# Feed-forward down product: high and low halves of the last chunk in one tile, two products instead of three

**Trace summary.** How to read it: one execution, slowest core, us unless ns; L and a number is a source line. 1 busy time by engine, 2 the same in 40 slices (tenths; PEclk the granted TensorE clock), 3 DMA queues, 4 the chain that set the end, 5 groups by cost and what they waited for, 6 DMA issues and landing times. The chain is left out here.

```text
span 816.6 us, 18538 instructions
## 1 busy us (share of the span) xinstructions
PE 746.1 (91%) x6480; PEld 617.2 (76%) x6480; DVE 602.5 (74%) x1281; ACT 446.7 (55%) x896; POOL 462.8 (57%) x532
## 2 busy tenths in 40 slices
PE   3899999877999999997899998999999998799998
PEld 2688887666877878776788886777777877688887
DVE  3356767557999999998744646899999999566543
ACT  2333444315777776775434434777777777444332
POOL 3423433247998998992033515898998996022030
PEclk9899999987999999999999999999999999999999
DMA  8100000200000000000300020000000000000000
GB/s 300 65 16 16 14 13 0 80 32 1 5 6 4 6 5 5 7 6 7 109 1 0 0 110 1 1 8 4 6 6 3 6 7 5 9 15 13 26 26 26
DMA packets 12592, 19.85 MB, mean 24 GB/s; under 512 B 928, under 2 KB 11648, under 8 KB 11904
## 3 DMA queue, kind: packets, MB, share of 16 engines
q1 hardware_dynamic: 12544, 19.21, 6.8%
HBM read 15.03 MB, written 2.10 MB: 21 GB/s over the span
## 5 line engine op out<-in xcount | busy, mean ns | idle before, releaser
L1517 POOL TENSOR_TENSOR rnorm<-ss,neg_half 128x8 f32<-128x8 f32 x64 | 107.1, 1673 | 6.2 <-POOL ss L1514 1.8
L449 PE MATMUL bank<-att_hi,hT_hi 128*128 128x512 f32 x188 | 84.9, 451 | 5.0 <-DVE hT_lo L1072 4.9
L922 ACT ACTIVATE squares<-bank 128x512 f32<-128x512 f32 x62 | 37.1, 598 | 75.3 <-PE bank L451 75.3
L1524 POOL TENSOR_TENSOR qk<-qk_a,qk_b 128x512 f32<-128x512 f32 x60 | 77.0, 1284 | 0.0
L451 PE MATMUL bank<-att_hi,hT_lo 128*128 128x512 f32 x188 | 76.2, 405 | 0.0
L450 PE MATMUL bank<-att_lo,hT_hi 128*128 128x512 f32 x188 | 76.0, 404 | 0.0
L856 ACT ACTIVATE x_E<-bank_set 128x1024 f32<-128x1024 f32 x32 | 31.0, 1022 | 80.2 <-PE bank_set L536 80.2
L1125 DVE TENSOR_REDUCE x_nm<-bank_set 128x8 bf16<-128x1024 f32 x32 | 37.7, 1219 | 43.2 <-PE bank_set L520 43.2
L1530 POOL TENSOR_TENSOR qk<-qk,rnorm 128x512 f32<-128x512 f32 x64 | 66.9, 1045 | 2.9
L1072 DVE TENSOR_TENSOR qm_lo<-bank,qm_hi 64x256 fp32r<-64x256 f32 x128 | 53.6, 419 | 13.8 <-ACT k_hi L851 12.9
L449 PE MATMUL bank_set<-ffn_hi,u_hi 128*128 128x256 f32 x192 | 60.6, 316 | 0.7 <-DVE u_lo L1072 0.7
(11 more groups left out here) (168 smaller groups left out, 2610.8 us busy)
## 6 DMA issues: line engine op xcount, KB each, us to landing
stage<-in_wffn SPq DMA_DIRECT2D x2, 2176.0 KB, 8.8
stage<-in_watt SPq DMA_DIRECT2D x2, 2048.0 KB, 10.6
ctx_sb<-in_ctx SPq DMA_DIRECT2D x8, 256.0 KB, 2.9
out<-y_all SPq DMA_DIRECT2D x8, 256.0 KB, 2.1
y_shift<-y_all SPq DMA_DIRECT2D x32, 63.5 KB
x_all<-in_x SPq DMA_DIRECT2D x1, 1792.0 KB, 11.3
wx_sb<-in_wx SPq DMA_DIRECT2D x1, 1024.0 KB, 7.3
select_sb<-in_select SPq DMA_DIRECT2D x1, 384.0 KB, 6.2
```

The source lines that it names most:

```text
L449: nc.tensor.matmul(out_ap, l_hi, r_hi, start=first, stop=False)
L1517: nc.gpsimd.tensor_tensor(rnorm[:, n, :], ss[:, n, :], neg_half[:, 0:H], ALU.pow).then_inc(g.rnorm_ready, 1)
L1524: nc.gpsimd.tensor_tensor(qk[a.slot][:, n, :], qk_a[:, n, :], qk_b[:, n, :], ALU.add).then_inc(g.qk_sum, 1)
```

**Timings so far.**

| what | value |
|---|---|
| time, median of 3 runs | 819.79 us (818.99 to 822.7) |
| the profiled execution's own time | 818.33 us |
| its span in the profile | 816.6 us |
| TensorE matmuls | 746.1 us busy, 91% of the span, 6480 instructions |
| TensorE weight loads | 617.2 us, 76% |
| VectorE | 602.5 us, 74% |
| GpSimd | 462.8 us, 57% |
| ScalarE | 446.7 us, 55% |
| mean granted TensorE clock | 0.983 of full speed |
| down products, high by high | 192 of them, 60.6 us busy, mean 316 ns |

**Computes.**

```python
def _layer(x, wqkv, qs, ksc, wo, lg, lb, w1, b1, w2, b2):
    ...
    x = x + o @ wo
    h = shift_token(x)
    mu = h.mean(-1, keepdims=True)
    var = h.var(-1, keepdims=True)
    h = (h - mu) / jnp.sqrt(var + 1e-05) * lg + lb
    h = h @ w1 + b1
    a, g = jnp.split(h, 2, axis=-1)
    h = a * jax.nn.gelu(g, approximate=False)
    x = x + h @ w2 + b2
    return x
...
x = x + _L0_xattn_ref(_layernorm(x, axis=-1), ctx_1024, ctx_1024, ...)
x = x + _L0_ffn_ref(_layernorm(x, axis=-1), L0_ffn_wqkv, ...)
```

**Modification.** The sixth chunk's high and low halves no longer stand in `u_hi` and `u_lo` but in one tile, `u_end`: the high half in rows 0 to 63, the low half in rows 64 to 127. The host repeats the tail rows of w2 in rows 64 to 105 of its last chunk. One product over 128 rows with the high part of w2 then gives high by high plus low by high, and one over 64 rows with the low part of w2 gives high by low.

```diff
--- before.py
+++ after.py
@@ -336,7 +336,8 @@
     zf_hi, zf_lo = (sf(n, [P, C2, GT * P], f32r) for n in ("zf_hi", "zf_lo"))
     gel = [sf(f"gel{i}", [P, GT * P]) for i in range(2)]
     u32 = [sf(f"u32{i}", [P, GT * P]) for i in range(2)]
-    u_hi, u_lo = (sf(n, [P, MFULL + 1, GT * P], f32r) for n in ("u_hi", "u_lo"))
+    u_hi, u_lo = (sf(n, [P, MFULL, GT * P], f32r) for n in ("u_hi", "u_lo"))
+    u_end = sf("u_end", [P, GT * P], f32r)
     held_f.close()
 
     bank = [held.enter_context(nc.psum_tensor(f"bank{i}", [P, 512], fp32))[:, :] for i in range(4)]
@@ -794,10 +795,15 @@
                 for m in chunks:
                     if (i, t) == (0, 0):
                         pe.wait_ge(g.u_lo_ready, gr * (MFULL + 1) + (m + 1))
-                    rows = slice(0, P if m < MFULL else 64)
                     cols = slice((2 * i + t) * P, (2 * i + t + 1) * P)
-                    last = split_product(bank[6 + i][:, t * D:(t + 1) * D], u_hi[rows, m, cols], u_lo[rows, m, cols],
-                                         w2_part(ffn_hi, m)[rows, :], w2_part(ffn_lo, m)[rows, :], m == 0, m == MFULL)
+                    to = bank[6 + i][:, t * D:(t + 1) * D]
+                    if m < MFULL:
+                        last = split_product(to, u_hi[:, m, cols], u_lo[:, m, cols],
+                                             w2_part(ffn_hi, m), w2_part(ffn_lo, m), m == 0, False)
+                    else:
+
+                        nc.tensor.matmul(to, u_end[:, cols], w2_part(ffn_hi, m), start=False, stop=False)
+                        last = nc.tensor.matmul(to, u_end[0:64, cols], w2_part(ffn_lo, m)[0:64, :], start=False, stop=True)
                 return last
 
             if i == 0:
@@ -1026,8 +1032,10 @@
             act.wait_ge(g.u_ready, gr * (MFULL + 1) + (m + 1))
             if m == 0:
                 wait(act, g.ffn_out_ready, gr * 2 + FIRST)
-            rows = slice(0, P if m < MFULL else TAIL)
-            copy(u_hi[rows, m, :], u32[m % 2][rows, :]).then_inc(g.u_hi_ready, 1)
+            if m < MFULL:
+                copy(u_hi[:, m, :], u32[m % 2][:, :]).then_inc(g.u_hi_ready, 1)
+            else:
+                copy(u_end[0:TAIL, :], u32[m % 2][0:TAIL, :]).then_inc(g.u_hi_ready, 1)
 
         def ffn_group(gr, l):
             for m in range(MFULL + 1):
@@ -1384,13 +1392,15 @@
             dve.wait_ge(g.u_hi_ready, gr * (MFULL + 1) + (m + 1))
             if m == 0:
                 wait(dve, g.ffn_out_ready, gr * 2 + FIRST)
-            rows = slice(0, P if m < MFULL else TAIL)
-            sub(u_lo[rows, m, :], u32[m % 2][rows, :], f(u_hi[rows, m, :])).then_inc(g.u_lo_ready, 1)
+            if m < MFULL:
+                sub(u_lo[:, m, :], u32[m % 2][:, :], f(u_hi[:, m, :])).then_inc(g.u_lo_ready, 1)
+            else:
+                sub(u_end[64:64 + TAIL, :], u32[m % 2][0:TAIL, :], f(u_end[0:TAIL, :])).then_inc(g.u_lo_ready, 1)
 
         def ffn_bias_rows():
 
-            nc.vector.memset(f(u_hi[32:64, MFULL, :]), 1.0)
-            nc.vector.memset(f(u_lo[32:64, MFULL, :]), 0.0)
+            nc.vector.memset(f(u_end[32:64, :]), 1.0)
+            nc.vector.memset(f(u_end[96:P, :]), 0.0)
 
         def ffn_residual(gr, n, l, halves=range(2)):
             if l == DEPTH - 1:
@@ -1662,6 +1672,7 @@
         out = np.zeros(((MFULL + 1) * P, D), w.dtype)
         out[:HID] = w
         out[HID] = bias
+        out[MFULL * P + 64:MFULL * P + 64 + TAIL] = w[MFULL * P:]
         return out
 
     wffn = np.stack([np.concatenate([rows_to_partitions(chunked(a["L0_ffn_w1"][l]).reshape(D, NM * P)),
```

**Outcome.** About level: a run takes 0.47% less time than it did.

| what | before | after |
|---|---|---|
| time, median of 16 runs each | 820.58 us (818.52 to 823.32) | 816.86 us (814.08 to 818.61) |
| ratio, 95% interval | | 0.9953 (0.9939 to 0.9966) |
| span of the profiled execution | 816.6 us | 816.4 us |
| TensorE matmuls | 6480, 746.1 us busy | 6448, 743.0 us busy |

The kernel became faster by 0.47%, which is 3.9 us of 820.58 (2.8 to 5.0 by the interval). The forecast was 816.0 us.

A forecast was written before the change was run, and what follows sets the result against it. The prediction took TensorE to bound the feed-forward stage; 32 removed products at a pitch of 0.12 us gave 3.8 us saved, with both row-count switches kept. It forecast 816.0 us, range 812.5 to 818.8.

The forecast's parts named there:

- nearly all that is saved on TensorE moves the stage's end: Feed-forward stage: TensorE is busy 35.00 of 35 us and 24.76 of 25 us, while VectorE and ScalarE have idle time.
- What is saved is the pitch, not the duration: Last chunk's products, 16 tiles in two layers: each of 32 removed saves 0.12 us, not 0.28 us; 3.8 us in all.
- The changes of row count stay: Each tile's end: still one switch to 64 rows and one back, about 0.20 us extra each way, so neither is saved.
- the two switches overlapping around a lone 64-row product: Each tile's end: gaps might fall from 0.99 to 0.77 us, 0.22 us a tile, 7.0 us in all; no separate chance.
- The way to a slower kernel: VectorE's low-half subtraction (0.68 us) doubles, eight groups wait 5.4 us longer, giving 821.4 us; chance of slower 0.05.
- The few tenths that were to be lost: First tile of a group, waiting for the low half: may lose a few tenths of the 3.8 us.
- the border of half a per cent: Whole kernel: chance 0.43 of faster by over 0.5%, 0.52 of within 0.5%; predicted a hair under half a per cent faster.

**Why the prediction was right.**

The change merged the last chunk's high and low halves of the feed-forward down product in one tile, so that two products do the work of three, and the kernel went from 820.58 to 816.86 us, ratio 0.9953 (0.9939 to 0.9966). The main cause is the bare removal of 32 matmuls of 256 columns from two stages in which TensorE hardly rests behind their entry; each was worth its pitch, the distance from one start to the next, of 0.12 us. With one of the three products simply left out of the kernel before, and every tile in its old place, the time was 816.42 us, ratio 0.9954 (0.9934 to 0.9973). Nothing else in the change is needed to explain the gain.

The granted clock isn't the main cause. In the second layer's feed-forward stage it was 1.00 throughout in the traces of all three kernels, and the stage took 111.90 us before, 110.24 after, and 110.08 with one product left out. In the first layer's stage it fell for a while in the trace after and not in the one before; with the 1.7 us that this cost added back, the gain there is about 1.9 us (113.57 before, 113.41 after). Over whole executions the mean granted clock was 0.9846 in 16 runs of after and 0.9831 in 17 of before; as an estimate, 0.0015 x 820 us = 1.2 us at most of the medians' difference could come from it. The comparison of the second layer's stages doesn't rest on it.

**TensorE bounds the stage.** The prediction held that nearly all that is saved on TensorE moves the stage's end. TensorE was busy 35.00 of 35 us in one stretch of the first layer's feed-forward stage and stayed so; the second layer's stage went from 111.90 to 110.24 us. The 1.66 us are a little less than 16 x 0.12 = 1.9. Of the rest, 0.09 us is a wait at the stage's entry that grew from 2.47 to 2.56 us; what took the other 0.15 us or so isn't shown. With one product left out and this wait unchanged, the stage fell by 1.82 us.

**What is saved is the pitch, not the duration.** The matmul shows 0.28 us, but a start follows a start by 0.12 us. By durations the forecast would have been 32 x 0.28 = 9 us, more than twice what was measured. The Trainium skill, page "TensorE: Matmul & The Clock Gate", section "Step-by-step: what each phase is for", says that back-to-back matmuls are as far apart as the columns they stream take, since one's drain overlaps the next one's fill. At 2.4 GHz that is an estimate of 0.107 us for 256 columns; this case's trace shows a little more, 0.12 us.

**The changes of row count stay.** The prediction said that going from 128 rows to 64 and back costs about 0.20 us each way and that the new order keeps both. The gaps over a tile's end were 0.99 us before and 0.87 after, one pitch less. With both products over 128 rows, they fell to 0.48 us and the kernel to 804.68 us, ratio 0.9828 (0.9798 to 0.9859): the two switches cost 0.39 us a tile, by the gaps some 12 us in the kernel. The medians differ by 12.2 us, but the two stages of the traces by 10.5 us, as the clock fell once more in that run; so the switches cost about three times what the change gained. A product of another row count starts 0.21 us after its forerunner instead of 0.12, and its weight load starts with it instead of 0.11 us ahead; the start after that comes late too (0.31 us after a lone 64-row product, 0.23 after a switch back to 128). The Trainium skill, page "TensorEngine Tiling (Array Packing)", section "Key Properties", states that "Mode switching requires drain". The late starts fit this, if going from 128 to 64 rows counts as such a switch; that the array is drained there is not shown.

**The rivals.** The prediction gave some weight to the two switches overlapping around a lone 64-row product, 0.22 us a tile and 7.0 us in all. They don't overlap: the gap behind it grew to 0.31 us. The way to a slower kernel, VectorE's subtraction taking twice as long because it writes into other rows than it reads, didn't come: its median was 0.686 us for writing the new tile and 0.681 before (over 128-row and 42-row ones together).

**The sum.** 32 x 0.12 = 3.8 us were forecast, taken in full from a median of 819.79 us in three runs of before, and 3.9 us (2.8 to 5.0) were measured. Over 16 runs the median of before is 820.58 us, which is nearly all that parts the forecast of 816.0 us from the 816.86 measured. That the total agrees to 0.1 us, well inside an interval 2.2 us wide, is luck. The few tenths that were to be lost where the first tile of a group waits for the low half didn't show there: in the second layer's stage TensorE waited three times for the low half in its down products, 0.7 us together, before and after alike. What was seen to be lost came at the stage's entry, 0.09 us. The lower end of the range, 812.5 us, allowed for the overlap that the traces now rule out. The forecast sat near the border of half a per cent, and so did the result; which side it would fall on was not to be read from the profile, and the measured interval (0.34 to 0.61%) still holds both.

**What to carry to other kernels.**

Price a matmul removed from a dense stream by the distance of two starts, and look in the timeline for the places where that distance jumps. Here a 64-row tail among 128-row products cost 0.39 us for each pair of switches, more than the products themselves, so padding the tail to 128 rows saved about three times what removing a product saved. Padding the three products of the kernel before, which needed fills with zeros in front of the stage, saved less (813.51 us, 7.3 less than its kernel before): the fills and a fall of the clock behind them took part of it back. Compare stages, not whole spans, when the gain is smaller than the spread between two executions.

**What the runs showed of the hardware.**

- A 64-row matmul of 256 columns streams no faster than a 128-row one (both 0.12 us apart among their own kind), and each switch between the two row counts costs about 0.20 us beyond the pitch.
- The clock level behind an idle time of about 2.5 us isn't the same in each execution. At the entry of the feed-forward stage TensorE idles 2.47 us before its third up chunk; the clock stayed at 1.00 behind it in both layers before and in the second layer after. In the first layer after, with the same idle time of 2.56 us as in the second, it fell to 0.50. With one product left out of the kernel before it fell in the first layer and not in the second, with 2.47 us in both. The row for the stretch of the first layer after reads:

```profile
399.00:401.00 2.00, 2.00 (x6) 1.61 (x5) 2.00 (x8) 0.18 (x1) 0.00 (x0) 0.50 0.07 22
```

- Each such fall cost 1.7 us of TensorE work where it was added up, almost half of what the whole change gained. What decides whether it comes isn't settled by these runs.
